# Keys put in order by ScalarE's writes of early rows and V, the last group moved by DMA as well, a later wait for the mask, and a new order of work

### Which function is being tuned?

```python
def attn(xn, ...):                       # 1024 tokens, 32 query heads of 128, 8 key heads
    q, k, v = xn @ dequant(qw_q), xn @ dequant(qw_k), xn @ dequant(qw_v)
    q, k = rope(q), rope(k)
    scores = q @ k.T / sqrt(128)         # a key head serves 4 query heads
    attn = softmax(where(causal, scores, -max))
    return (attn @ v) @ dequant(qw_o)
def ffn(xn):                             # base linear + top-2 of 8 LoRA experts
    return xn @ W_base.T + b_base + lora(xn)
out = x + attn(layernorm(x)) + ffn(layernorm(x))
```

### What was edited?

For rows 0 to 3 the exponential writes to a new buffer, `early`, with the keys of a tile interleaved by 4; the first half of V is interleaved in the same way by the copy out of PSUM. K keeps its plain layout: for rows 4 to 7 the matmul takes the tiles in the order `b j k`, in runs of 32 consecutive elements. The last group is moved like the others. The mask gets a buffer and a place in the order of loads, and DVE waits for it ahead of the first row maximum instead of within the statistics. One of four context buffers is dropped. The numbers of warming matmuls, the durations in the planner and all the tables of the order are new.

```diff
-WARMING = {("turn_x", 0): 16, ("turn_x", 2): 8, ("turn_x", 4): 5, ("turn_x", 6): 3}
+WARMING = {("turn_x", 0): 16, **{("turn_x", t): 2 for t in range(1, NT)}}
 def moved_tiles(u):
-    return MOVED if u + 1 < NKV else 0
+    return MOVED
 def late_rows(u):
-    return range(4, NT) if u + 1 < NKV else range(NT - 1, 3, -1)
+    return range(4, NT)
-WHEN = {"turn_x": (-2.178, -2.067), "lora": (-2.59, 0.227), "base": (-1.078, -0.191),
...
+WHEN = {"turn_x": (-2.362, -2.184), "lora": (-2.758, 0.434), "base": (-1.331, 0.139),
...
-        return 3 * sum(max(0.109, 0.4435e-3 * n) for n in (min(step[2] + 1, 4) * P, (step[2] - 3) * P) if n > 0)
+        return (0.28, 0.352, 0.526, 0.7, 0.98, 1.06, 1.24, 1.4)[step[2]]
...
+        early = sb("early", [P, prob_at[4]])
-        ctx_high = sb("ctx_high", [P, CONTEXTS, HALF], f32r)
-        ctx_low = sb("ctx_low", [P, CONTEXTS, HALF], f32r)
+        ctx_high = sb("ctx_high", [P, 3, HALF], f32r)
+        ctx_low = sb("ctx_low", [P, 3, HALF], f32r)
+        mask_sb = sb("mask_sb", [P, P])
+        def context_slot(u, c):
+            return 2 if c else u % 2
...
-            for n in range(3):
-                load_weight(*loads[n])
-            load_tables()
-            sp.dma_start(rope_b[:, 0:P], mask).then_inc(mask_loaded, 16)
-            sp.dma_start(ids[:, :], expert_ids).then_inc(ids_loaded, 16)
             for kind, *of in ORDER["SP"]:
-                if kind == "load" and tuple(of) not in loads[:3]:
+                if kind == "load":
                     load_weight(*of)
+                elif kind == "tables":
+                    load_tables()
+                elif kind == "mask":
+                    sp.dma_start(mask_sb[:, :], mask).then_inc(mask_loaded, 16)
+                    sp.dma_start(ids[:, :], expert_ids).then_inc(ids_loaded, 16)
...
                 at = slice(prob_at[i], prob_at[i + 1])
-                nc.scalar.activation(probs[:, at], probs[:, at], ACT.Exp, bias=negmax[:, i:i + 1], scale=-1.0,
+                row, to = probs[:, at], probs[:, at]
+                if i < 4:
+                    row = row.rearrange("p (t b k) -> p t b k", t=i + 1, b=4)
+                    to = early[:, at].rearrange("p (t k b) -> p t b k", t=i + 1, b=4)
+                nc.scalar.activation(to, row, ACT.Exp, bias=negmax[:, i:i + 1], scale=-1.0,
...
-                nc.scalar.activation(V_turned[:, c, :], place(step), ACT.Copy, scale=...).then_inc(values_copied, 1)
+                to, ps = V_turned[:, c, :], place(step)
+                if c == 0:
+                    to, ps = to.rearrange("p (t k b) -> p t k b", t=4, b=4), ps.rearrange("p (t b k) -> p t k b", t=4, b=4)
+                nc.scalar.activation(to, ps, ACT.Copy, scale=...).then_inc(values_copied, 1)
...
             def row_max(u, i):
+                if (u, i) == first_max:
+                    mask_rows()
...
                 if kind == "stats":
                     row_stats(*of)
-                    if of[0] == GROUPS - 1:
-                        mask_rows()
...
                         if i >= 4 and lo == 0 and moved_tiles(u):
-                            keys = [ap.rearrange("p (j k b) -> p b j k", j=MOVED, b=4) for ap in keys]
+                            keys = [ap.rearrange("p (j b k) -> p b j k", j=MOVED, b=4) for ap in keys]
...
-                    mm = nc.tensor.transpose(place(step)[:, q * P:(q + 1) * P], probs[:, at:at + P], ident[:, :])
+                    mm = nc.tensor.transpose(place(step)[:, q * P:(q + 1) * P], (probs if c else early)[:, at:at + P], ident[:, :])
```

More of the change, by code:

```diff
@@ L23 @@
 TINY, FLOOR = 2.0 ** -60, 1e-30
-BANKS, TURNS, LOWS, CONTEXTS, LANDING = 7, 3, 2, 4, 4
+BANKS, TURNS, LOWS, LANDING = 7, 3, 2, 4
 LIN = ("ar", "b", "base0", "base1", "base2", "base3")
@@ L47, in late_rows @@
 def late_rows(u):
-    return range(4, NT) if u + 1 < NKV else range(NT - 1, 3, -1)
[L54 to L59, removed]
+    return range(4, NT)
+WHEN = {"turn_x": (-2.362, -2.184), "lora": (-2.758, 0.434), "base": (-1.331, 0.139), "first_k": (-1.847, -0.744),
+        "k": (-1.858, -1.081), "first_q": (-0.883, -0.347), "q": (-0.904, -0.75), "scores0": (-0.229, 0.35),
+        "scores1": (-0.273, -0.032), "turn0": (0.243, 0.344), "turn1": (0.296, 0.814), "values0": (-0.586, -0.037),
+        "values1": (0.866, 1.508), "output": (1.656, 1.713), "late_output": (0.605, 1.001), "last_output": (0.169, 0.886),
+        "first_v": (-1.299, 0.039), "v": (-0.718, -0.552), "turn_v": (-0.81, 0.154), "finish": (8.152, 9.424)}
+WEIGHTS = {"k": -1.521, "q": -1.835, "o": 0.916, "v": -0.808, "ar": -3.269, "b": -1.771, "first_k": -2.452, "first_v": -1.072}
 def spread(steps, lo, hi):
@@ L112, in seconds @@
     if kind == "scores":
-        return 3 * sum(max(0.109, 0.4435e-3 * n) for n in (min(step[2] + 1, 4) * P, (step[2] - 3) * P) if n > 0)
+        return (0.28, 0.352, 0.526, 0.7, 0.98, 1.06, 1.24, 1.4)[step[2]]
     if kind == "values":
-        return 3 * max(0.109, 0.4435e-3 * (HALF - max(0, step[3] - 4 * step[2]) * P))
+        return (0.7, 0.527, 0.352, 0.282)[max(0, step[3] - 4 * step[2])]
     if kind == "turn":
-        return 0.11 * (4 - max(0, step[3] - 4 * step[2]))
-    return {"project": 0.455, "output": 0.455, "lora_a": 1.31, "base": 3.5, "turn_v": 0.44, "turn_hidden": 0.22}.get(kind, 0.44)
@@ L122 @@
[L122 to L126, removed]
@@ L127 @@
-WAKES = {"PE": 0.235, "ACT": 0.18, "DVE": 0.15, "POOL": 0.12, "SP": 0.07}
-STALLED = 0.09
-TURNED = ("turn", "turn_v", "turn_x", "turn_hidden")
[L130 to L135, removed]
+        return 0.109 * (4 - max(0, step[3] - 4 * step[2]))
@@ new lines, in seconds @@
+    if kind == "project":
+        return 0.476 if step[2] == "q" else 0.463
+    return {"output": 0.478, "lora_a": 1.35, "base": 3.57, "turn_hidden": 0.22}.get(kind, 0.44)
+TAKES = {"stats": (1.67, 1.75), "root": (0.1, 0.2), "invert": (0.08, 0.16), "scale": (1.42, 1.46), "normalise": (0.71, 0.81), "inverse": (0.42, 0.52),
+         "add": (0.79, 0.88), "linear": (0.79, 0.88), "row": (0.6, 0.69), "most": (2.1, 2.19), "floor": (2.0, 2.1), "scale_inverse": (2.05, 2.14), "ratios": (1.05, 1.1),
+         "norm": (0.6, 0.7), "logits": (0.9, 1.0), "route_exp": (0.15, 0.25), "routing": (6.7, 6.85), "gather": (1.92, 2.02), "lora_read": (0.2, 0.3),
+         "context": (0.52, 0.63), "vt": (0.57, 0.75), "sum": (1.36, 1.29), "split": (1.93, 2.0), "context_low": (1.24, 1.29), "square": (0.63, 0.72),
+         "moved": (0.52, 0.63), "moved_low": (1.21, 1.29)}
@@ new lines @@
+RESCALES = {"k": (0.57, 0.68), "v": (0.57, 0.67), "q": (0.71, 0.82), "output": (0.72, 0.82)}
+TERMS = {"k": (2.3, 2.28), "q": (2.66, 2.67)}
+WEIGHT, LINEAR = (0.7, 0.63), (1.96, 2.0)
+WAKES = {"PE": 0.045, "ACT": 0.024, "DVE": 0.06, "POOL": 0.1, "SP": 0.017}
+STALLED, DRAINS = 0.082, 0.17
+ISSUES = {"move": 2.55, "sums": 2.55, "k": 0.6, "v": 0.6, "q": 0.55, "o": 0.55, "a": 0.6, "b": 0.4, "x_own": 0.6, "store": 0.4, "tables": 3.0, "mask": 1.3}
+ALONE = {"move": 4.1, "sums": 4.05, "k": 3.2, "v": 3.0, "q": 2.9, "o": 2.85, "a": 3.5, "b": 2.8, "x_own": 3.7, "store": 2.2, "tables": 5.5, "mask": 3.0}
@@ new lines @@
+QUEUED = {"move": 1.3, "sums": 1.1, "k": 1.25, "v": 1.2, "q": 0.9, "o": 0.85, "a": 1.6, "b": 0.75, "x_own": 1.8, "store": 0.3, "tables": 3.6, "mask": 0.4}
+X_LANDS = (6.6, 8.7, 10.4, 12.1)
+TURNED = ("turn", "turn_v", "turn_x", "turn_hidden")
+AHEAD, SPARE = 25.42, 0
+SLACK = {"square": 22.37, "moved": 47.77, "moved_low": -0.06, "ratios": 1.37, "stats": -1.65, "scale": 80.51, "normalise": 41.52,
+         "gather": 23.61, "logits": -35.18, "routing": 11.54, "lora_read": -69.94, "high": -14.44, "low": 26.37, "max": 4.79,
+         "exp": 2.58, "inverse": -1.35, "norm": 44.97, "rescale": 1.67, "terms": 10.55, "sum": -23.66, "split": -26.85, "read": -5.54,
+         "vt": -54.66, "turn_v": -11.36, "context": -10.05, "context_low": 5.59, "weight": 18.64, "first_weight": 16.83}
@@ L242, in awaited @@
         if kind == "routing":
-            return [("route_exp",)]
+            return [("route_exp",), ("mask",)]
         if kind == "linear":
@@ L247, in awaited @@
             u, i = at
-            return [("scores", u, i)] + ([("inverse", u - 1, i // 4)] + ([("move", u - 1, i)] if i >= 4 else []) if u else [("normalise", NT - 1)])
+            return [("scores", u, i), ("mask",)] + ([("inverse", u - 1, i // 4)] + ([("move", u - 1, i)] if i >= 4 else []) if u else [("normalise", NT - 1)])
         if kind == "exp":
@@ L267, in awaited @@
         if kind == "context":
-            n = half_at[tuple(at)]
-            before = [("output", at[0] - 2, 1, 1, 1)] if n >= CONTEXTS else [("lora_a", 1)] if n < 2 else [("base", 1)]
+            u, c = at
+            before = ([("output", u - 1, 1, 1, 1)] if u else [("base", 1)]) if c else [("output", u - 2, 1, 1, 1)] if u >= 2 else [("lora_a", 1)]
             return [("norm", *at)] + before
@@ L278, in awaited @@
             n = rotation_at[tuple(at)]
```

(84 more changed lines are left out.)

### What does the profiler show before the change?

The page is one execution under the profiler, slowest core; times in us unless marked ns, Lnnn a source line. Parts: engine busy times, 40 slices in busy tenths (PEclk is TensorE's granted clock), DMA queues, the critical chain, the costliest instruction groups (busy, mean ns, idle before and its releaser), DMA issues.

```text
span 347.4 us, 5505 instructions; the slowest of 8 cores (342.4 to 347.4 us)
## 1 busy us (share of the span) xinstructions
PE 312.1 (90%) x1742; PEld 246.3 (71%) x1742; DVE 252.3 (73%) x570; ACT 252.0 (73%) x556; POOL 225.4 (65%) x268
## 2 busy tenths in 40 slices
PE   5096899999899989998999999999999999898974
PEld 2065769765866779687967896788677878697953
DVE  3814798796949477787867896688668966977655
ACT  1179973749967678699749975998779776977732
POOL 2469867948783769558845996498829990793400
PEclk9679999999999989999999999999999999999999
DMA  7957650346715703562425542563255223343101
GB/s 198 267 175 149 165 113 2 87 107 149 164 46 115 182 2 112 153 161 62 122 63 151 151 123 68 146 153 108 67 144 167 87 77 93 74 122 98 32 0 62
DMA packets 47342, 39.23 MB, mean 113 GB/s; under 512 B 4560, under 2 KB 36944, under 8 KB 47312
## 3 DMA queue, kind: packets, MB, share of 16 engines
q1 hardware_dynamic: 47168, 38.70, 42.6%
q10 hardware_dynamic: 144, 0.17, 0.4%
HBM read 26.79 MB, written 0.52 MB: 79 GB/s over the span
## 4 chain that ended last, share of the span: by engine, by line
PE 53%; ACT 14%; DVE 9%; SPq 8%; DMA 6%; POOL 4%; issue 4%; ACTq 0%; DVEq 0%; POOLq 0%
PE ring L1378 20%; PE O_ps L1378 10%; PE ring L1383 10%; PE ring L1384 8%; SPq L763 4%; ACT ring L1050 4%; ACT ring L1055 4%; DMA rope_b<-in_mask 3%; PE ring L1535 3%; ACT probs L1010 3%; DMA moved<-probs 2%; SPq L739 2%; ACT PT_high L950 2%; PE ring L1505 1%; DVE Y L1320 1%
## 5 line engine op out<-in xcount | busy, mean ns | idle before, releaser
L1383 PE MATMUL ring<-xnT_high,W 128*128 128x256 f32 (+1 forms) x256 | 89.5, 366 | 10.2 <-ACT ring L1050 3.3
L849 POOL TENSOR_SCALAR W<-landed 128x512 fp32r<-128x512 int32 x80 | 49.5, 618 | 51.4 <-PE ring L1384 43.7
L1384 PE MATMUL ring<-xnT_low,W 128*128 128x256 f32 (+1 forms) x256 | 82.8, 338 | 0.0
L1055 ACT ACTIVATE ring<-ring,ratios 128x256 f32<-128x256 f32 x160 | 63.6, 457 | 6.7 <-PE ring L1384 6.5
L1050 ACT ACTIVATE ring<-ring,ratios 128x512 f32<-128x512 f32 x96 | 60.7, 708 | 10.4 <-PE ring L1384 9.6
L1383 PEld LDWEIGHTS ring<-xnT_high,W 128*128 128x128 f32 x256 | 48.1, 188 | 26.2 <-ACT ring L1050 11.7
L1261 DVE CUSTOM_DVE_ANT_0 probs<-ring,mask_row 128x128 f32<-128x128 f32 (+5 forms) x64 | 48.0, 754 | 23.7 <-PE ring L1378 23.3
L1010 ACT ACTIVATE probs<-probs,negmax 128x128 f32<-128x128 f32 (+5 forms) x64 | 49.8, 779 | 15.9 <-DVE negmax L1261 15.1
L867 POOL TENSOR_TENSOR rope_a<-rope_a,rope_b 128x512 f32<-128x512 f32 x32 | 41.1, 1285 | 21.8 <-DVE rope_b L1247 14.8
L1384 PEld LDWEIGHTS ring<-xnT_low,W 128*128 128x128 f32 x256 | 48.3, 189 | 2.9
L950 ACT ACTIVATE PT_high<-ring 128x512 fp32r<-128x512 f32 (+1 forms) x68 | 29.7, 481 | 22.7 <-PE ring L1535 22.7
(11 more groups left out here) (137 smaller groups left out, 653.4 us busy)
## 6 DMA issues: line engine op xcount, KB each, us to landing
landed<-in_qw_q SPq DMA_DIRECT2D x32, 256.0 KB, 3.8
landed<-in_qw_o SPq DMA_DIRECT2D x32, 256.0 KB, 3.4
moved<-probs SPq DMA_DIRECT2D x112, 64.0 KB, 2.3
R_sb<-rinv_rows SPq DMA_DIRECT2D x64, 64.0 KB, 2.1
probs<-in_x SPq DMA_DIRECT2D x4, 512.0 KB, 7.4
landed<-in_qw_k SPq DMA_DIRECT2D x8, 256.0 KB, 3.5
landed<-in_qw_v SPq DMA_DIRECT2D x8, 256.0 KB, 4.0
landed<-in_w_base_t SPq DMA_DIRECT2D x4, 256.0 KB, 3.5
```

Of the source, the lines that this page charges most:

```text
L849: nc.gpsimd.tensor_scalar(W[:, weight_slot(w), :], landed[:, m % LANDING, 0:HID], -ZERO, 1.0, ALU.add, ALU.mult).then_inc(weight_done, 1)
L1055: done = nc.scalar.activation(bank[:, two(n)], bank[:, two(n)], ACT.Copy, scale=by)
L1383: nc.tensor.matmul(dst, weights, high, start=first, stop=True, skip_group_check=True)
L1384: return nc.tensor.matmul(dst, weights, low, start=False, stop=True, skip_group_check=True)
```

### How fast was the old version?

| | |
|---|---|
| median of 3 runs | 346.99 us (346.63 to 347.16) |
| the profiled execution, its own time | 349.16 us |
| span of its slowest core | 347.4 us (cores 342.4 to 347.4) |
| PE busy | 312.1 us, 90% |
| DVE / ACT / POOL busy | 252.3 / 252.0 / 225.4 us, 73% / 73% / 65% |
| chain that ended last | PE 53%, ACT 14%, DVE 9%, DMA queue 8%, DMA 6% |
| exponentials, 64 instructions, 4.5 tiles of 128 on average | 779 ns each |
| four transposes in a row on the chain that ended last | 0.44 us |
| one `moved` transfer, from issue to landing | 2.3 us |
| PE's longest wait, until the first normalised tile | 11.2 us |
| granted clock of PE, mean of the core | 0.978 |

### What did the forecast say?

The prediction took TensorE to bound the kernel where the change acts; 18 us from plain reads, 1.8 from transposes and 3 from the mask made 23 us, less 4 us given back, for 328 us, range 320 to 338 us.

### Faster or slower?

Faster: a run takes 5.8% less time than it did.

The changed kernel takes 326.85 us (median of 4 runs, 326.20 to 328.03), the kernel before 346.81 us beside it. The ratio is 0.942, with a 95% interval of 0.940 to 0.944: 20 us less. The forecast was 328 us, in a range of 320 to 338 us.

A forecast was written before the change was run, and what follows sets the result against it.

The forecast's parts named there:

- Plain reads cost half: 128x512 score matmuls on TensorE: stepped reads of K take 0.44 us, runs of 32 elements should take 0.23 us.
- What leaves TensorE's stream leaves the time, 18 us: TensorE, groups 0 to 6: 84 matmuls, each 0.21 us shorter, take 18 us off the time until another engine fills up.
- The new order only gives back: Waits on ScalarE and VectorE, last group's moves, one buffer gone: 4 us given back; at worst, near 350 us.
- The mask, 3 us: VectorE stands 4.64 us until the mask lands, normalisation of later tiles behind it; perhaps 3 us comes back.
- Sixteen transposes of the last group, 1.8 us: Last group on TensorE: 16 transposes go, at 0.44 us for four, saving 1.8 us.
- ScalarE has room for slower writes: ScalarE's interleaved writes could be slower, but it has 7 us spare in 40, from 240 to 280 us.

### Why the total was right and its terms were not

The main cause of the 20 us: TensorE bounds this kernel, its score matmuls with stepped keys took 0.44 to 0.46 us where plain ones take 0.23, and the new order of work feeds the shortened stream. Neither half does it alone. With only the stepped read put back the changed kernel took 340.1 us instead of 326.85. With only the plain read, the kernel before took 0.978 of its time (0.969 to 0.987), 7.7 us less; with everything but the plain read, 0.975 (0.966 to 0.984), 8.7 us less. The two together gave 0.942. The mean span of the cores, which is steadier than the slowest core, says it more sharply: of 344.4 us the halves alone take 7.7 and 9.6 us, both together 23.1 us.

- *Plain reads cost half.* Right. The forecast took from a projection's reads in runs of 32 that K in such runs would go at the plain rate, and the changed kernel's score matmuls follow each other at 0.23 us. The Trainium skill says in "SBUF — State Buffer", section "Specifications (TRN2)", that SBUF has cachelines of 16 bytes and needs two hits in a line for full bandwidth. The trace agrees: with a step of 4 float32 elements, 16 bytes, the matmul took 0.44 to 0.46 us, with runs of 32 elements 0.23 us.
- *What leaves TensorE's stream leaves the time, 18 us.* This step failed. In the old order the plain read brought 7.7 us. TensorE's idle time from 62 to 285 us rose from 6.2 to 13.3 us on average over the cores: GpSimd waited 6 to 11 us on a core for K's weights, whose loads stood in the DMA queue behind the issues of moved rows, and TensorE waited for GpSimd, ScalarE and VectorE in turn. On seven of the eight cores its granted clock fell to one half (1.2 GHz) within that stretch, after such waits on the core that was read closely, and on one core it stayed at full. When those loads were issued earlier, the wait for them went, and on the same core waits for ScalarE took its place. In the new order the read brought more, 11.5 us by the ratios and 13.5 us by the mean span of the cores, and still not all that it freed.
- *The new order only gives back.* The forecast counted the order as a risk and put in a minus of 4 us, for waits on ScalarE and VectorE, the last group's moves and the dropped buffer. This was the wrong sign: the change without its plain read was 8.7 us faster than before. TensorE's idle time in that stretch fell from 6.2 to 1.0 us with the stepped reads, and rose only to 4.3 us with the plain ones, on average over the cores. This gain made up for what the read did not bring.
- *The mask, 3 us.* Failed. Moving that wait alone gave 0.999 of the time (0.996 to 1.002): a wait of 4.64 us on VectorE was covered by others behind it, and the scores start at 60.5 to 61.4 us with it and without, on the cores read.
- *Sixteen transposes of the last group, 1.8 us.* Failed. Without the last group's moves the changed kernel took 325.1 us, no more than with them. The moves are issued one after the other by one queue, sixteen in 11.6 us, and most of that stands on the chain that ended last; the forecast had counted one transfer of 2.3 us, a copy and a subtraction.
- *ScalarE has room for slower writes.* Not quite: the forecast put their cost at nothing. The early exponentials took 0.5 us more for 512 elements, and with plain writes the slowest core was 1.1 us faster, within the spread, and the mean span of the cores 2.7 us shorter, beyond it.

So the sum came out close, 328 against 326.85, by luck: terms that were too large and a gain that was left out cancelled. Open is which part of the new order carries its 8.7 us: the tables, the assumed durations, the places of the loads and the warming matmuls were not tried one by one. The late mask, tried in the kernel before, and the moved last group are not its source.

### What carries over to other kernels?

A shorter matmul on the engine that bounds the kernel is worth its time only as far as the next operands are there; with a fixed order, look at what that engine will catch up with, loads that queue behind other issues first, and plan the order anew together with the cut. A wait in a trace is worth nothing until it is known what the waiting engine would have met behind it. A run with one part put back tells such terms apart; a total that comes out right does not.

### What did the runs show of the hardware that was not expected?

- ScalarE's exponentials took 1.7 times as long when they wrote with a step of 4 float32 elements: 1268 ns stepped and 751 ns plain for 512 elements, in otherwise equal kernels; for 128 elements it was 540 and 418 ns. The copy of V out of PSUM, which now reads one half with a step of 32 elements and writes in a row, took no longer, 701 ns on average against 761 ns before.
- The DMA queue mostly took 0.59 to 0.70 us from one moved tile to the next, in the last group, so the burst of sixteen kept it 11.6 us, and what stood behind it in the queue, the transfers of the reciprocal softmax sums, was issued from 301.39 us on.
- The cores of one execution took different times for the same program: in the profiled execution of the changed kernel 317.9 us at a mean granted clock of 0.987 and 324.8 us at 0.961, the fastest and the slowest core. The clock alone does not order them: in another execution the core with the lowest clock, 0.961, took 323.9 us, and the slowest took 326.1 us at 0.965.
